# Attention with paced filler work on eight cores: the same short order of work in every step, in place of alternating long ones

## The edit

The plan now gives each step a list of items in one order: scores of two tiles (in `step`), then the values of the oldest tiles whose exponentials are due (two as a rule), then the sums, or up to half of a filler job (whole, if it costs 4 slots or less, a slot being a 512-column matmul), or nothing. The pace of fillers is given per step and no longer per two steps: 3.2 slots in the first 256 steps, 2.65 up to step 768 and 3.3 after. What is unused carries on up to 11 slots. VectorE follows the same lists, so that the copy of the group's output comes where its last values stand in the list, and a job is emptied where its last matmul stands.

```diff
-SLOTS_A_PHASE = 6.7
-SLOTS_FIRST = 7.4
+SLOTS_MID = 2.65
+SLOTS_LAST = 3.3
+SLOTS_FIRST = 3.2
-Z_SLOTS = 5.0
-CHORE_A_PHASE = 1.2
+CHORE_A_STEP = 0.6
...
-            mine, here, ended = [], [], []
-            if s >= NST and s % 2 == 0:
-                a_phase = SLOTS_FIRST if s < 256 else SLOTS_A_PHASE
-                credit = min(credit + a_phase, a_phase)
-                time = min(time + CHORE_A_PHASE, 2.0)
+            mine, items = [], []
+            if s >= NST:
+                credit = min(credit + (SLOTS_FIRST if s < 256 else SLOTS_MID if s < 768 else SLOTS_LAST), 11.0)
+                time = min(time + CHORE_A_STEP, 2.0)
...
-            if s >= NST and d == 2:
+            ready = 2 * s - 3 - done_v
+            edge = 31 - done_v % 32 if done_v % 32 < 31 else 32
+            n = min(ready, edge, 4)
+            for u in range(done_v + 1, done_v + 1 + n):
+                items.append(("v", u))
+                self.valued[u] = s
+            done_v += n
+            if d == 2:
                 assert now is None
-                credit -= Z_SLOTS if g <= 16 else 2.5
+                credit -= 2.5
                 self.z_at[s] = self._begin(("Z", g - 1))
                 self._end(self.z_at[s])
-            elif s >= NST and (s % 2 == 0 or now is None and p == 7 and not first
-                               and back and back[0][0] == "O2"):
-                if now is None:
-                    pick = next((q for q in (first, back) if q and job_ready(q[0], s)
-                                 and (d or self.all_of(q[0]) <= credit + OVERDRAW)), None)
-                    if pick is not None:
-                        now, at = self._begin(pick.pop(0)), 0
-                if now is not None:
-                    kind = self.jobs[now]
-                    n = self.n_slots(kind) - at
-                    if d and n * self.cost(kind) > credit + OVERDRAW:
-                        n = min(n, (self.n_slots(kind) + 1) // 2)
-                    here = [(now, at + i) for i in range(n)]
-                    credit -= n * self.cost(kind)
-                    at += n
-                    if at == self.n_slots(kind):
-                        self._end(now)
-                        ended.append(now)
-                        ended_at[kind] = s
-                        now = None
+                items.append(("z", self.z_at[s]))
+                continue
+            if now is None and n < 4:
+                pick = next((q for q in (first, back) if q and job_ready(q[0], s)
+                             and self.all_of(q[0]) <= credit + OVERDRAW), None)
+                if pick is not None and (d != 1 or self.all_of(pick[0]) <= 4.0):
+                    now, at = self._begin(pick.pop(0)), 0
+            if now is not None:
+                kind = self.jobs[now]
+                n = self.n_slots(kind) - at
+                if at == 0 and n * self.cost(kind) > 4.0:
+                    n //= 2
+                items += [("f", now, at + i) for i in range(n)]
+                credit -= n * self.cost(kind)
+                at += n
+                if at == self.n_slots(kind):
+                    self._end(now)
+                    ended_at[kind] = s
+                    now = None
...
-                if s % 2:
-                    for u in range(2 * s - 6, 2 * s - 2):
-                        values(u)
-                elif s in plan.z_at:
-                    sums(plan.z_at[s])
-                for j, i in plan.slots[s]:
-                    filler(j, i)
+                for item in plan.phases[s]:
+                    if item[0] == "v":
+                        values(item[1])
+                    elif item[0] == "z":
+                        sums(item[1])
+                    else:
+                        filler(item[1], item[2])
...
-            for u in range(2 * NSTEP - 4, 2 * NSTEP):
+            for u in range(plan.first_left, 2 * NSTEP):
                 values(u)
...
-                for j in plan.done[s]:
-                    if jobs[j][0] == "V" and jobs[j][2] == 0:
-                        v.wait_ge(s_wv, (jobs[j][1] + 1) * 48)
-                    consume(j)
-                if s % NST == 1:
-                    copy_po(s // NST - 1)
-                if s in plan.z_at:
-                    norm(plan.z_at[s])
+                for item in plan.phases[s]:
+                    if item[0] == "v" and item[1] % 32 == 31 and item[1] < 2 * NSTEP - 1:
+                        copy_po(item[1] // 32)
+                    elif item[0] == "z":
+                        norm(item[1])
+                    elif item[0] == "f" and item[2] == plan.n_slots(jobs[item[1]]) - 1:
+                        j = item[1]
+                        if jobs[j][0] == "V" and jobs[j][2] == 0:
+                            v.wait_ge(s_wv, (jobs[j][1] + 1) * 48)
+                        consume(j)
                 add(s)
```

More of the change, by code:

```diff
@@ L58, in __init__ @@
         self.head = []
-        self.slots = []
-        self.done = []
+        self.phases = {}
+        self.valued = {}
         self.chores = []
@@ L163, in chore_ready @@
             return all(ended_at.get(k, s) < s for k in need)
+        done_v = 27
         for s in range(NSTEP):
@@ L192, in _build @@
                 mine.append(c)
-            if s >= NST and d == 2:
+            self.chores.append(mine)
+            self.phases[s] = items
+            if s < NST:
+                continue
[7 more added lines that the diff above has]
+            if d == 2:
@@ L218, in _build @@
-            self.chores.append(mine)
-            self.slots.append(here)
-            self.done.append(ended)
+                items.append(("z", self.z_at[s]))
+                continue
+            if now is None and n < 4:
[3 more added lines that the diff above has]
+                    now, at = self._begin(pick.pop(0)), 0
@@ new lines, in _build @@
+            if now is not None:
[10 more added lines that the diff above has]
+                    now = None
+        self.first_left = done_v + 1
@@ L252, in _build @@
             for i in range(16):
-                assert ended_at[("V", v, i)] < 16 * NST * v + i - 2
+                assert ended_at[("V", v, i)] < self.valued[512 * v + 2 * i]
 def build_nc():
```

## The program it belongs to

```python
x = hidden_states                       # (8, 4096, 1024) float32
xn = layernorm(x)
q, k, v = (heads(xn @ W.T + b) for W, b in ((Wq, bq), (Wk, bk), (Wv, bv)))   # 16 heads of 64
attn = softmax(q @ k.T / 8)
y = merge(attn @ v) @ Wo.T + bo
f = real(ifft(fft(xn, axis=-1) @ (w_real + 1j * w_imag))) + bias             # along the 1024 features
out = x + y + f
```

## Baseline

| | before |
|---|---|
| time, median of 3 runs (lowest to highest) | 2076.54 us (2075.36 to 2076.74) |
| profiled execution: time / span | 2075.86 us / 2074.3 us |
| PE (TensorE matmul) busy | 1882.3 us (91%) |
| ACT (ScalarE) busy | 1962.8 us (95%) |
| DVE (VectorE) busy | 1679.2 us (81%) |
| spans of the 8 cores | 2067.2 to 2074.3 us |
| granted TensorE clock, mean | 0.995 to 0.996 |

### Its profile

The page is one execution under the profiler, slowest core; times in us unless marked ns, Lnnn a source line. Parts: engine busy times, 40 slices in busy tenths (PEclk is TensorE's granted clock), DMA queues, the critical chain, the costliest instruction groups (busy, mean ns, idle before and its releaser), DMA issues.

```text
span 2074.3 us, 42118 instructions; the slowest of 8 cores (2067.2 to 2074.3 us)
## 1 busy us (share of the span) xinstructions
PE 1882.3 (91%) x12224; PEld 716.0 (35%) x12224; DVE 1679.2 (81%) x1905; ACT 1962.8 (95%) x2137; POOL 34.0 (2%) x67
## 2 busy tenths in 40 slices
PE   4989888889999999999999999999999999999876
PEld 2533333234443333343333333333433333333321
DVE  5968898897678788778777877887878888888787
ACT  4989999999999999999999999999999999999995
POOL 0000001000000000000000000000000000000000
PEclk9999999999999999999999999999999999999998
DMA  8432003300021211001121121210002322333474
GB/s 208 152 77 42 12 1 62 57 4 1 1 45 42 62 60 33 2 1 35 51 72 52 42 62 57 56 52 11 7 1 42 92 82 92 103 102 123 139 236 148
DMA packets 65973, 130.74 MB, mean 63 GB/s; under 512 B 7776, under 2 KB 8800, under 8 KB 65632
## 3 DMA queue, kind: packets, MB, share of 16 engines
q1 hardware_dynamic: 55440, 110.65, 16.9%
q0 software_dynamic: 9744, 17.31, 5.3%
q10 hardware_dynamic: 576, 0.09, 0.0%
HBM read 99.19 MB, written 46.14 MB: 70 GB/s over the span
## 4 chain that ended last, share of the span: by engine, by line
PE 64%; ACT 12%; issue 11%; DVE 10%; DMA 1%; ACTq 0%; DVEq 0%; SPq 0%; POOL 0%; POOLq 0%
PE pS L541 21%; PE pO L556 19%; ACT pbuf L682 12%; PE pF L520 5%; PE pF L488 4%; PE pF L479 4%; PE pF L465 4%; DVE psum_p L837 3%; PE pF L472 3%; DMA slots<-x 1%; DVE qbuf L730 1%; PE pF L500 1%; PE pF L573 1%; PE pS L543 1%; DVE xnt L751 1%
## 5 line engine op out<-in xcount | busy, mean ns | idle before, releaser
L682 ACT ACTIVATE pbuf<-pS 128x1024 f16<-128x1024 f32 x2048 | 1904.5, 1072 | 63.5 <-PE pS L543 54.0
L837 DVE TENSOR_TENSOR psum_p<-psum_p,pbuf 128x2048 f16<-128x2048 f16 x864 | 1056.6, 1223 | 188.4 <-ACT pbuf L682 170.1
L541 PE MATMUL pS<-qbuf,kbuf 64*128 64x512 f16 x1888 | 634.0, 381 | 76.9 <-ACT pbuf L682 38.9
L543 PE MATMUL pS<-qbuf,kbuf 64*128 64x512 f16 x1888 | 641.0, 385 | 0.0
L556 PE MATMUL pO<-pbuf,slots 128*64 128x512 f16 x2048 | 542.2, 386 | 1.7 <-DVE po_copy L825 1.6
L558 PE MATMUL pO<-pbuf,slots 128*64 128x512 f16 x2048 | 542.6, 386 | 0.0
L541 PEld LDWEIGHTS pS<-qbuf,kbuf 64*128 64x128 f16 x1888 | 154.5, 93 | 568.2 <-issue 559.5
L556 PEld LDWEIGHTS pO<-pbuf,slots 128*64 128x64 f16 x2048 | 184.4, 109 | 281.0 <-issue 178.8
L558 PEld LDWEIGHTS pO<-pbuf,slots 128*64 128x64 f16 x2048 | 185.0, 109 | 0.0
L543 PEld LDWEIGHTS pS<-qbuf,kbuf 64*128 64x128 f16 x1888 | 155.4, 93 | 0.0
L520 PE MATMUL pF<-xnt,slots 128*128 128x512 f16 x496 | 126.2, 382 | 22.3 <-DVE xnt L751 16.6
(11 more groups left out here) (80 smaller groups left out, 1089.6 us busy)
## 6 DMA issues: line engine op xcount, KB each, us to landing
part_scr<-xh SPq DMA_DIRECT2D x112, 256.0 KB, 2.2
slots<-x SPq DMA_DIRECT2D x32, 512.0 KB, 4.6
xh<-x SPq DMA_DIRECT2D x64, 256.0 KB, 3.1
xh<-part_scr SPq DMA_DIRECT2D x60, 256.0 KB, 3.1
xnt<-part_scr SPq DMA_DIRECT2D x52, 256.0 KB, 4.1
out<-xnt SPq DMA_DIRECT2D x52, 256.0 KB, 2.6
out<-xh SPq DMA_DIRECT2D x12, 256.0 KB, 2.9
wkb<-wk POOLq DMA_DIRECT2D x8, 256.0 KB, 6.1
```

The source lines that it names most:

```text
L541: te.matmul(b[:, 0:512], k[0:64, kc * 128:(kc + 1) * 128], q[0:64, :], start=True, stop=True)
L543: te.matmul(b[:, 512:1024], k[64:128, kc * 128:(kc + 1) * 128], q[64:128, :], start=True, stop=True, tile_position=(64, 0)).then_inc(s_sc, 1)
L682: sc.activation(pbuf(s)[:, (u % 2) * 1024:(u % 2 + 1) * 1024], ps[sbuf_of(u)], AF.Exp, bias=-LN64, scale=0.125).then_inc(s_ex, 1)
L837: v.tensor_tensor(psb(g), psb(g), pbuf(s), ALU.add).then_inc(s_add, 1)
```

## On the chip

The edit cost 4.7% of the run time.

The changed kernel is slower: the ratio to the kernel before is 1.0466 (95% interval 1.0448 to 1.0485). The changed kernel took 2172.7 us (2171.9 to 2173.0) against 2076 us before, about 97 us more. The profiled execution took 2173.0 us, its span is 2171.5 us.

What follows compares the result with a forecast made beforehand. The prediction took ScalarE's exponentials to bound the kernel, with 63.5 us idle ahead of them. A gain of 23 us from evener steps, less 5 us charged, made minus 18 us: 2058 us, range 2036 to 2092.

Steps and rivals of the forecast that it cites:

- what bounds the kernel: ScalarE's exponentials, 1904.5 us in all, with 63.5 us idle ahead of them; TensorE reordering can't give much over 60 us.
- a gain of 23 us from more even steps: Across the kernel: fewer filler matmuls behind each step's scores, so scores come less often late; 23 us gained.
- a cost, of which it charged 5 us: Extra changes of kind, and VectorE: output copy needed one step sooner, jobs following on the filler bank; 5 us charged.
- 8 us to be gained there: Before 500 us, where TensorE waits for VectorE's DFT work: 8 of the 24.6 us of ScalarE's waits gained.
- the half microsecond at each that the prediction feared: At the 63 group ends, in the slower alternative: waits for VectorE's copies, half a microsecond each, use up TensorE's slack.
- 1.4 more changes of kind: In each two steps, 504 times, some 0.09 us a change: 63 us, nearly half of TensorE's roughly 135 us idle time.
- 10 in the middle: The 1500 us between 500 and 2000 us: 10 of some 21 us of ScalarE's waits gained.
- 5 at the end: Behind 2000 us, where fillers now last longer: 5 of 8.2 us of ScalarE's waits gained.
- About 1.6 us behind its scores: In each new step: two values and at most four or five filler matmuls, about 1.6 us, follow the scores.
- The way named for the other side: Last quarter and 63 group ends: added changes and waits for VectorE's copies use up TensorE's slack; 2095 us; slower 0.31.

## Looking back

### Why the prediction was wrong

The prediction was 18 us faster (2058 us, range 2036 to 2092); the kernel became 97 us slower. The prediction had three parts: what bounds the kernel, a gain of 23 us from more even steps, and a cost, of which it charged 5 us.

**What bounds the kernel.** That ScalarE's exponentials set the pace, and that what counts is how late TensorE brings scores, was right. ScalarE's idle time ahead of the exponentials went from 63.5 to 139.5 us, and with the overlap that late exponentials lose (22.4 us of busy time) that is the whole loss.

**The main cause.** The prediction charged 5 us for VectorE, for the copy of a group's output that is needed one step sooner and for jobs that follow each other on the one filler bank. This was the term that failed. The new order puts VectorE's deliveries directly in front of TensorE, and VectorE works in order and is often late. Two edits that only change where jobs stand gave back 28 us together (2144.8 us with both), and a third wait, which neither removes, takes some 13 us more in steps 768 to 960 alone:

- The new rule for picking jobs lets small D1 jobs (four matmuls of the Fourier filter, fed by VectorE's sums) go ahead of K and Q jobs, twelve in one group of 16 steps instead of five. TensorE then waits for VectorE to make the sums and empty the bank, 3.7 us in the longest case. This is the largest piece that one edit took back: with the first D1 jobs set apart as before the change, TensorE's wait for the bank of the D1 jobs in steps 16 to 96 fell from 10.3 to 2.1 us, these steps from 198.7 to 170.0 us (158.7 before), and the whole time by 18.8 us, to 2153.9. The edit also takes 48 of 224 slots of filler work out of these steps, so the 28.7 us aren't all VectorE's. The prediction saw that TensorE waits for VectorE in this stretch and counted on 8 us to be gained there; it didn't follow which jobs the plan would pick.
- Two halves of a job stand in neighbouring steps and the next job right behind, so the 0.69 us emptying and what comes before and after it fall on TensorE's path. With the second half moved ahead of its step's values the wait of 0.2 us behind an O1 job (part of the output product) vanished, and the time fell by 10.0 us, to 2162.7.
- Behind the normalization of a group VectorE is late, and the next job waits about 1 us in each group of steps 768 to 960. The old order has a smaller wait of this kind one step later; the difference over the steps concerned is 13.4 us. With no job started in the step right behind the softmax sums (and second halves first) the wait moved one step on and little was gained (2157.9 us, from 2162.7). With matmuls left out of the filler jobs in both orders, so that TensorE was below ScalarE's pace there, the wait stayed: it makes up 15.5 of the 18.3 us between the orders in these steps.
- The copy that is needed one step sooner met a sum that waited for its weights, at step 18: TensorE stood 6.57 us. The weights come late in the old order, too, so the net loss over steps 16 to 24 is 6.9 us; with the values in fours again, and so one step later, some 4 us of it went. At the other 62 group ends no wait for the copy shows up as idle time, but the starts of the matmuls show 5.3 us in all, 0.2 us at 24 of them and 0.55 at one, against the half microsecond at each that the prediction feared.

**A term that isn't in the prediction.** It puts at nothing that the new pace moves filler work: 90 slots (512-column matmuls) more stand in the steps before 256 and 90 fewer in steps 256 to 768, where TensorE had slack. In steps 160 to 256 TensorE's work without any waiting went from 1.74 to 1.91 us a step, over ScalarE's 1.81, about half of the rise for 38 more slots and half for more changes of kind; these steps took 12.8 us more. No run keeps the new order with the old amounts, so what this costs is open; 90 slots are an estimated 19 us of TensorE at 0.215 us each, and some of it is slack.

**The second cause, TensorE's own work.** The prediction counted 1.4 more changes of kind (between scores, values and fillers) in two steps, 0.09 us each, 63 us in all, and took it that idle time would swallow them. The count was fair: over two steps they rose by 1.4 in steps 256 to 768 and by 1.9 in steps 768 to 960. Alone they are cheap: the kernel before, with as many changes put in by splitting its values, took 2091.0 us, 15 us more. But they use the slack with which TensorE could make up for VectorE's lateness. A step with half of an 8-slot job takes 2.05 us without any waiting (0.227 between its scores, 0.31 to its values, 0.24 between them, 0.315 to the filler, 3 x 0.215 within it, 0.311 to the next scores) against ScalarE's 1.81, and two such steps stand side by side: a pair with a whole job adds up to 4.10 us where the old order's pair adds up to 3.88. With fewer filler matmuls in both orders these came about 14 us closer, from 69 to 55 us.

On this point the Trainium skill's page "TensorEngine Tiling (Array Packing)" (Key Properties) says that TensorE drains when the tiling mode changes. The trace agrees: scores, values and fillers use different modes here, and a change takes about 0.31 us from start to start against 0.215 to 0.24 without one.

**The gain from even steps.** The prediction expected 23 us from it: 10 in the middle, 8 early, 5 at the end. No run shows such a gain over the old order. Within the new order even steps are worth something: with the values in fours in every other step, every job in its place (and the D1 jobs apart, second halves first), the kernel took 2163.5 us, 18.7 us more than with values in each step, although TensorE then had less to do. The end gained 6.8 us (steps 960 to 1023), near the 5 forecast, but in part by luck: 22 of its 126 slots of filler work had moved to earlier steps, and with 128 slots there it gained 3.4 to 4.1 us. The middle (256 to 768) lost 15.5 us, with 90 slots less to do, and the early stretch (16 to 160) 49.3. "About 1.6 us behind its scores" was set against ScalarE's pace without the scores themselves; with them the step is over that pace.

**The way named for the other side.** "Added changes and VectorE's copies use up the slack, 2095 us" had much of the mechanism and a fifth of the size (19 of 97 us). It placed it in the last quarter and at the group ends, while half of the loss (49.3 us) came in steps 16 to 160.

**What stays open.** The pieces above (28 us by the two edits, some 13 to 15 us of the wait behind the normalization, 6.9 us around step 18, about 14 us by TensorE's own work) don't add up to 97 us; about a third isn't assigned to one cause by any run. With both edits (D1 jobs apart, second halves first) steps 96 to 160 still take 14 us more than before; the second lot of D1 jobs, still crowded, is a likely cause, but these steps also hold 160 slots instead of 144, and no run separates the two. No run makes VectorE's sums or its normalization shorter, so the wait behind it is shown by its place in the timeline and by its staying when TensorE had less to do.

### What to carry to other kernels

When work is cut finer and packed evenly, ask of each shared buffer how long it now lies free between two users, and what else stands in the in-order queue of the engine that empties it; a gap that looked like waste may be what hid that engine. Add up a step's whole time with its changes of kind and compare it with the pace of the engine that bounds the kernel, for two full steps in a row and not for the mean. And run the planner on paper before judging it, and count the jobs that it puts into each stretch: a change in the rule for picking jobs, or in the pace, can move whole classes of jobs, and here the crowded D1 jobs were the largest piece that a single edit took back (18.8 us).

### What the runs showed of the hardware

Waits shorter than a matmul's overlap don't appear as idle time: matmuls are shown 0.38 us long at starts 0.215 us apart, and the wait of 0.2 us behind an O1 job was seen only in the starts. The exponentials lose more than their wait: ScalarE's busy time rose by 22.4 us for the same 2048 exponentials, since one that starts late doesn't overlap the one before (395 start behind the end of the one before, 254 before the change). And a stall goes along with a lower TensorE clock: TensorE stood from 127.1 to 133.6 us, waiting for the copy, and from 131.1 us on the granted clock was 0.5, the 1.2 GHz level, for 6.8 us; the matmuls of the softmax sums started 0.43 us apart (0.21 at full clock), as the timeline after shows. In steps 16 to 96 the clock was at this level for 20.4 us in all, before the change for 3.4.

```profile
134.46 0.63 PE L581 MATMUL pF<-psum_p,onest 128*64 128x512 f16 x1
...
134.89 0.63 PE L581 MATMUL pF<-psum_p,onest 128*64 128x512 f16 x1
```
